# The scale of the experts' weights from sums of squares on ScalarE instead of a maximum on VectorE

**Trace summary.** The page is one execution under the profiler, slowest core; times in us unless marked ns, Lnnn a source line. Parts: engine busy times, 40 slices in busy tenths (PEclk is TensorE's granted clock), DMA queues, the critical chain, the costliest instruction groups (busy, mean ns, idle before and its releaser), DMA issues.

```text
span 904.6 us, 23195 instructions
## 1 busy us (share of the span) xinstructions
PE 800.7 (89%) x6536; PEld 691.2 (76%) x6537; DVE 608.7 (67%) x1695; ACT 367.9 (41%) x744; POOL 506.3 (56%) x505
## 2 busy tenths in 40 slices
PE   6798778688885299999999999999999999899993
PEld 5576666566664198898898898989889898789992
DVE  5789988888888664566566565566465575476652
ACT  2566656656563042333343333333333343243330
POOL 4134777877876744555555455455455464464554
PEclk9898999799585599999999999999999999999997
DMA  6254476476363632323333233223233242233221
GB/s 164 66 161 154 153 232 210 123 215 219 104 202 113 229 115 83 107 75 98 103 94 96 80 86 97 78 84 102 70 105 91 59 117 84 65 112 100 76 68 56
DMA packets 76846, 105.02 MB, mean 116 GB/s; under 512 B 20206, under 2 KB 59246, under 8 KB 76786
## 3 DMA queue, kind: packets, MB, share of 16 engines
q1 hardware_dynamic: 56434, 52.63, 21.6%
q0 software_dynamic: 19776, 50.63, 16.5%
q10 hardware_dynamic: 576, 1.07, 0.3%
HBM read 61.50 MB, written 46.45 MB: 119 GB/s over the span
## 4 chain that ended last, share of the span: by engine, by line
PE 30%; DMA 28%; issue 16%; DVE 14%; POOL 5%; ACT 3%; POOLq 1%; SPq 1%; DVEq 1%; ACTq 0%
DMA xs<-out_dram,yidx 12%; DMA out_dram<-xs,yidx 6%; PE bank L1462 5%; PE bank L1463 5%; PE bank L1464 5%; DMA wst<-in_L_ffn_W_dram 4%; PE bank L1357 3%; POOL out_dram L651 2%; PE bank L1489 2%; PE bank L1490 2%; PE bank L1491 2%; DVE wmax L1034 2%; DVE xs L1249 2%; DVE wall L1050 2%; DMA xs<-out_dram,yidx_small 2%
## 5 line engine op out<-in xcount | busy, mean ns | idle before, releaser
L1462 PE MATMUL bank<-rows,wall 128*128 128x256 f16 (+1 forms) x1136 | 300.4, 268 | 7.1 <-DVE xs L1233 7.0
L1464 PE MATMUL bank<-rows,wall 128*128 128x256 f16 (+1 forms) x1136 | 300.2, 268 | 0.0
L1463 PE MATMUL bank<-rows,wall 128*128 128x256 f16 (+1 forms) x1136 | 300.1, 268 | 0.0
L788 ACT ACTIVATE exh<-xs 128x512 f16<-128x512 f32 (+1 forms) x142 | 86.4, 609 | 325.6 <-DVE xs L1233 325.6
L651 POOL DMA_INDIRECT out_dram<-xs,yidx x128 | 129.9, 1015 | 156.5 <-DVE xs L1249 133.8
L642 POOL DMA_INDIRECT xs<-out_dram,yidx x128 | 135.8, 1061 | 80.7 <-DMA out_dram<-xs,yidx 42.6
L589 POOL DMA_INDIRECT disp<-rows,idx x128 | 134.2, 1049 | 54.6 <-issue 54.3
L1249 DVE SCALAR_TENSOR_TENSOR xs<-bank,gate,xs 128x256 f32<-128x256 f32 (+1 forms) x142 | 65.9, 470 | 146.4 <-DMA xs<-out_dram,yidx 124.5
L1489 PE MATMUL bank<-wall,exh 128*128 x540 | 147.3, 273 | 1.7 <-DVE xs L1249 0.8
L1490 PE MATMUL bank<-wall,exh 128*128 x540 | 147.3, 273 | 0.0
L1491 PE MATMUL bank<-wall,uu 128*128 x540 | 147.2, 273 | 0.0
(11 more groups left out here) (206 smaller groups left out, 1157.9 us busy)
## 6 DMA issues: line engine op xcount, KB each, us to landing
wst<-in_L_ffn_W_dram SPq DMA_DIRECT2D x24, 512.0 KB
x1s<-disp SPq DMA_DIRECT2D x36, 260.0 KB, 3.0
xs<-in_x_dram SPq DMA_DIRECT2D x16, 512.0 KB, 5.4
out_dram<-x1s SPq DMA_DIRECT2D x16, 512.0 KB, 5.4
whs<-disp SPq DMA_DIRECT2D x28, 260.0 KB
adjs<-in_adj_dram SPq DMA_DIRECT2D x16, 128.0 KB, 5.7
disp<-rows,idx POOLq DMA_INDIRECT x128, 4.4
xs<-out_dram,yidx POOLq DMA_INDIRECT x128, 2.8
```

The source lines that it names most:

```text
L1462: v.matmul(dst, hi, xh[:, k, :], start=(k == 0), stop=False)
L1463: v.matmul(dst, hi, xl[:, k, :], start=False, stop=False)
L1464: last = v.matmul(dst, lo, xh[:, k, :], start=False, stop=(k == KD - 1))
```

**Starting point.**

- median of 3 runs: 902.35 us (901.97 to 905.4)
- profiled execution, its time and its span: 906.31 us, 904.6 us
- granted TensorE clock over the span: 0.936
- busy share of the span: PE 89%, DVE 67%, ACT 41%, POOL 56%
- busy in 140 to 174 us (one pair of steps, 34 us): PE 26.8, DVE 30.3, ACT 20.3, POOL 26.5 us
- busy in 312 to 905 us (second stage, 593 us): PE 567.8, DVE 346.3, ACT 204.3, POOL 305.2 us
- chain that ended last, within 0 to 330 us: issue 12.9%, DMA of wst 10.2%, PE L1357 8.8%, DVE L1034 (wmax) 6.1%, DVE L1050 (wall) 5.0%, DMA of wtops 2.8%
- ACT L726, the high part of one matrix (128x1024): 1.14 us each, 24 of them
- ACT L717, copy of one turned block (128x512): 0.58 to 0.60 us
- ACT L711, the four exponentials of one group with their sums: 143.13 to 144.57 us: 1.44 us

**Task.**

```python
def _L0_ffn_ref(x, Wg, bg, W1, W3, W2):
    xt = x.reshape(-1, D)                       # 8192 tokens, D = 256
    logits = xt @ Wg + bg
    top_vals, top_idx = jax.lax.top_k(logits, TOP_K)
    top_probs = jax.nn.softmax(top_vals, axis=-1)
    gate_w = zeros((T, E)).at[arange(T)[:, None], top_idx].add(top_probs)
    def body(y, expert):
        w1, w3, w2, g = expert                  # 256x512, 256x512, 512x256, one of 8 experts
        h = jax.nn.silu(xt @ w1) * (xt @ w3)
        return (y + g[:, None] * (h @ w2), None)
    ...
x = x + _L0_gnn_ref(_layernorm(x), adj, L0_gnn_W, L0_gnn_a)
x = x + _L0_ffn_ref(_layernorm(x), Wg, bg, W1, W3, W2)
```

**Modification.** VectorE's maximum over the three matrices, at the end of each even step, is gone. ScalarE squares each of the three matrices with a summing output (`accum_out`), in three places of the odd step: behind the attention's exponentials of the group before, behind the first copy of the turned block, and behind the exponentials of the scores. The squares themselves go into the place in `wall` that the high part overwrites later. What SyncE spreads are the sums of squares. VectorE's `weights_scale` then has three small operations between its reduction and the one that makes the scale, not two. The first expert's squares stand at the end of a step of their own.

```diff
-            def spread_wmax(it):
-                sp.wait_ge(wmax_ready, it + 1)
-                sp.dma_start(wtop.rearrange("a (p m) -> (a p) m", p=P), wmax[:]).then_inc(wtop_stored, 16)
+            def spread_wsq(it):
+                sp.wait_ge(wsq_ready, 3 * (it + 1))
+                sp.dma_start(wtop.rearrange("a (p m) -> (a p) m", p=P), wsq[:]).then_inc(wtop_stored, 16)
                 wait_apart(sp, wtop_stored, 16 * it + 16)
...
+            def weights_squares(e, m):
+                act.wait_ge(w_loaded, 48 * (e + 1))
+                after(act, wtop_stored, 16 * e)
+                v.activation(wall[:, bass.ds(e * WE + 2 * m * WM, WM)], wst[:, m, :], ACT.Square, scale=2.0 ** -32,
+                             accum_out=wsq[:, m:m + 1]).then_inc(wsq_ready, 1)
...
                 if k % 2 == 0 and Group(q, k - 4).exists(NG):
                     gate_exp(Group(q, k - 4))
+                if k % 2 == 1 and k > 1 and here.exists(NG):
+                    weights_squares(here.pair, 0)
                 if old.exists(NG):
                     x1_turned(old, 0)
+                if k % 2 == 1 and k > 1 and here.exists(NG):
+                    weights_squares(here.pair, 1)
                 if here.exists(NG):
                     att_exp(here)
+                if k % 2 == 1 and k > 1 and here.exists(NG):
+                    weights_squares(here.pair, 2)
...
+                if k == -1:
+                    for m in range(3):
+                        weights_squares(0, m)
...
-            def weights_max(it):
-                dve.wait_ge(w_loaded, 48 * (it + 1))
-                after(dve, wtop_stored, 16 * it)
-                v.tensor_reduce(wmax[:], wst[:], AX_X, ALU.max, apply_absolute_value=True).then_inc(wmax_ready, 1)
...
-                v.tensor_reduce(wmaxa[:], wtops[:].rearrange("p q m -> p m q"), AX_X, ALU.max).then_inc(wmaxa_ready, 1)
-                dve.wait_ge(wmaxa_ready, it + 1)
-                cw.link(v.tensor_scalar(ebits[:], wmaxa[:].bitcast(I32), 0x7F800000, None, ALU.bitwise_and))
-                cw.link(v.tensor_scalar(ebf[:], ebits[:], 27.0 * 2 ** 23, None, ALU.max))
-                v.tensor_scalar(sbits[:, bass.ds(it, 1), :].rearrange("p a b -> p (a b)"), ebf[:], -1.0,
-                                268.0 * 2 ** 23, ALU.mult, ALU.add).then_inc(wscale_ready, 1)
+                v.tensor_reduce(wnorms[:], wtops[:].rearrange("p q m -> p m q"), AX_X, ALU.max).then_inc(wnorms_ready, 1)
+                dve.wait_ge(wnorms_ready, it + 1)
+                cw.link(v.tensor_scalar(ebits[:], wnorms[:].bitcast(I32), 0x7F800000, None, ALU.bitwise_and))
+                cw.link(v.tensor_scalar(ebits[:], ebits[:], 3.0 * 2 ** 23, 0.5, ALU.add, ALU.mult))
+                cw.link(v.tensor_scalar(ebits[:], ebits[:], 0x7F800000, None, ALU.bitwise_and))
+                v.tensor_scalar(sbits[:, bass.ds(it, 1), :].rearrange("p a b -> p (a b)"), ebits[:], -1.0,
+                                174.0 * 2 ** 23, ALU.mult, ALU.add).then_inc(wscale_ready, 1)
...
-                if not odd and k > 0 and here.exists(NG):
-                    weights_max(here.pair)
```

More of the change, by code:

```diff
@@ L162, in gat_moe_kernel @@
         wst = sb("wst", [P, 3, WM])
-        wmax = sb("wmax", [P, 3])
-        wmaxa = sb("wmaxa", [P, 3])
+        wsq = sb("wsq", [P, 3])
+        wnorms = sb("wnorms", [P, 3])
         wtops = sb("wtops", [P, P, 3])
@@ L167, in gat_moe_kernel @@
         sbits = sb("sbits", [P, NE, 3], I32)
-        ebf = sb("ebf", [P, 3])
         hsum = sb("hsum", [P, NE])
@@ L337, in gat_moe_kernel @@
         w_loaded = sem("w_loaded")
-        wmax_ready = sem("wmax_ready")
-        wmaxa_ready = sem("wmaxa_ready")
+        wsq_ready = sem("wsq_ready")
+        wnorms_ready = sem("wnorms_ready")
         wtop_stored = sem("wtop_stored")
@@ L435, in load_adj @@
                     .then_inc(adj_loaded[g.slot2], 16)
-            def spread_wmax(it):
-                sp.wait_ge(wmax_ready, it + 1)
-                sp.dma_start(wtop.rearrange("a (p m) -> (a p) m", p=P), wmax[:]).then_inc(wtop_stored, 16)
+            def spread_wsq(it):
+                sp.wait_ge(wsq_ready, 3 * (it + 1))
+                sp.dma_start(wtop.rearrange("a (p m) -> (a p) m", p=P), wsq[:]).then_inc(wtop_stored, 16)
                 wait_apart(sp, wtop_stored, 16 * it + 16)
-                after(sp, wmaxa_ready, it)
+                after(sp, wnorms_ready, it)
                 sp.dma_start(wtops[:].rearrange("p q m -> p (q m)"), wtop.to_broadcast([P, P * 3])).then_inc(wtop_loaded, 16)
@@ L460, in step @@
                 if scaled_here(k) and here.exists(NG):
-                    spread_wmax(here.pair)
+                    spread_wsq(here.pair)
                 if k == -1:
@@ L856, in _ @@
             c3, c4, c5, cw = (Chain(dve, chain3, 2), Chain(dve, chain4, 12), Chain(dve, chain5, 5),
-                              Chain(dve, chainw, 2))
+                              Chain(dve, chainw, 3))
             def stats1(g, j):
@@ L1105, in step @@
                     score_columns()
-                if k == -1:
-                    weights_max(0)
                 if front.exists(NG):
```

**Forecast.** The first stage's loop of the weights was taken to bound: 2.65 - 0.6 + 0.25, about 2.3 us, less 0.7 (1.6, or 0.4 in places); about 1 us over seven pairs is 7 us, so 909 us, range 887 to 919.

**Outcome.** The kernel now needs 3.3% more time.

| | before | after |
|---|---|---|
| median of 4 runs | 903.88 us | 934.12 us (927.79 to 936.83) |
| ratio to before | 1 | 1.0332 (95% interval 1.0295 to 1.0369) |
| profiled span | 904.6 us | 935.1 us |
| granted TensorE clock over the span | 0.936 | 0.909 |
| busy DVE, ACT | 608.7, 367.9 us | 584.1, 395.0 us |

The changed kernel is slower by 30 us. All of it lies in the first stage: in the chain of waits TensorE begins on the routed tiles at 312.5 us before and at 342.7 us after, and 592 us are left in both. VectorE has 24.6 us less to do, ScalarE 27.1 us more.

The account below looks back on a forecast made before the run.

Parts of the forecast that it names:

- The loop and the new wait: First stage, weights' loop: the 5 us saved on VectorE become a wait for the row; the loop grows about 1 us a pair.
- The size of the sums' lateness: ScalarE's odd step: sums ready 6.0 us after the weights land, against 3.35 for the maximum, so 2.65 us later.
- The trip: Row through HBM: 2.7 us to the read's issue, 4.1 to landing, as before; 0.6 us of slack taken off.
- The give-back: Around VectorE's low parts: 0.7 us of the loop's growth comes back, and another 1.2 us of issue in some pairs.
- The way to a faster kernel that was named: First stage: odd step's VectorE work sets the loop, 4.7 us back in seven pairs, about 870 us; chance of faster 0.32.

**Why the prediction was right in its direction and wrong in its size.**

**The cause.** The changed kernel is 3.3% slower (934.12 against 903.88 us) because each expert's sums of squares are ready 3.8 us later after the weights' load than the maximum was, and VectorE then stands waiting for the row that goes to HBM and back: 42.2 us in eight places, where it had waited 1.0 us. The norms, routing and low parts that VectorE's program has behind it wait too, and with them the next load of weights; the loop of a pair of steps grew from 33.28 to 38.23 us. With the same three squares moved together to the first place, ahead of the copy, the wait fell to 9.5 us and the time to that of the kernel before (898.7 us against 900.08 us of the kernel before beside it, ratio 0.9997, 0.9972 to 1.0023). With all work left in its place and only VectorE's wait for the row taken away, it was 898.92 us (ratio 0.9969, 0.9942 to 0.9996).

**The loop and the new wait: right.** The prediction said that what leaves VectorE turns into a wait for the row, and that the loop of the weights grows. Both were seen: the wait of 42.2 us, and 4.95 us more for a loop.

**The size of the sums' lateness: this step failed.** The prediction let the sums stand 6.0 us behind the weights' landing: three squares with their sums (4.0 us) and, between them, the durations of one copy (0.60) and four exponentials (1.44). It counted what stands between the squares as work and not as waits. In the changed kernel the five pairs took 6.8, 9.0, 7.8, 6.8 and 6.3 us from the first square's start to the last sum's end, 7.3 in the mean, though the work in it is less than was counted: the read of a sum overlaps the next square, so three squares alone take 3.2 us. The rest is waiting for others: in one pair the copy stood 3.84 us waiting for TensorE's transposes, with the second square behind it, and in other pairs the exponentials waited for VectorE's score minima, which stood behind VectorE's wait for a later group's input (2.7 and 2.0 us in two pairs). The kernel before could have warned of it: there the copies had waited 26.7 us for transposes in 17 places, up to 4.8 us, and the exponentials 29.2 us for the score minima in 11. The predicted lateness was 2.65 us a pair and the measured one 3.8.

**The trip: this step failed too, and by the most.** The prediction took over the trip of the kernel before, less 0.6 us by which the row had lain ready. From the store's issue to VectorE's reduction it was 7.5 us before and 8.7 after: 1.2 us more where 0.6 less had been counted. The row's read landed after 5.3 us in the median, not 4.1. In the five pairs SyncE issued the load of an input (512 KB) 0.6 to 1.0 us behind four of the reads, which took 7.1, 4.3, 5.9 and 6.4 us; in the kernel before it came 2.2 to 3.9 us behind, and they took 3.1 to 4.2. With the squares together in the first place the distance was 1.3 to 2.8 us, and the reads took 3.6 to 4.5. That the inputs' loads slow the read was not tried by itself, and one close read was as quick as the others, so it is likely and not shown. That the store of a 1.5 KB row takes microseconds is in line with a rule of the Trainium skill (SBUF — State Buffer, The DMA setup-cost knee): every transfer pays roughly 2 us whatever its size. Here the store took 2.1 to 3.7 us. The read, which waits for it and writes the row to all 128 partitions, took 4.3 to 7.1 us more.

**The give-back: this step failed.** The prediction took off 0.7 to 1.9 us a pair for idle time that had stood around the low parts. From the reduction to the next load it was 14.3 us before and 14.2 after, with one small operation more in it: next to nothing was given back. The rows that the prediction read belong to the pair with the longest such stretch, 15.7 us before and 14.2 after; in the other three it grew by 0.2 to 0.5 us. And VectorE was not idle in the 0.7 us (172.84 to 173.53): its two low parts ran from 172.32 to 174.80, after an idle 0.39 us. Together, about 1 us a pair was forecast, and 4.95 us were measured; over the first stage that is 30 us instead of 7. Of the 4 us missed in a loop, the trip makes 1.8, the lateness 1.1 and the give-back about 1.

**ScalarE's load: a small part.** With the squares added to the kernel before, in the same three places and to no use, the time rose by 0.64% (0.36 to 0.93), so this can stand for about 6 of the 30 us (3 to 8 by the interval). With the squares all in the first place, and with the wait for the row taken away, ScalarE had the same work and nothing was lost.

**The way to a faster kernel that was named: wrong as well.** If the 4.7 us a pair that the maximum and the wait ahead of it had taken on VectorE had come back, the time would have been 870 us by the prediction. With neither the maximum nor the wait for the row, the kernel took 898.92 us and the loop 33.25 us, as before (33.28). VectorE then waited 10.2 us for TensorE's row of scores and 9.7 us for inputs in the first stage. These waits stand where the maximum had stood; that they alone hold the loop at its length was not shown.

**What stays open.** Over the loops of the weights (from the load issued at 44 to 49 us to the one issued six loops later) TensorE's granted clock was 0.88 before and 0.80 after, 0.89 with the squares together in the first place and 0.87 without the wait for the row; single loops of the kernel before had from 0.70 to 0.95. So in these runs a lower mean clock comes with the waits and goes with them. In the pair whose weights' load was issued at 125.72 us, TensorE of the changed kernel was busy 1.04 of the 2 us from 128 to 130 us; from 132 to 140 us it was busy throughout and was granted 0.50, its lower level of 1.2 GHz, and the copy's wait of 3.84 us lies in this stretch. How much of the 3.8 us is the clock's share was not separated.

**What to carry to other kernels.**

Work that feeds a trip through HBM is better placed where its own input sets its start than among operations of the same engine that wait for others: here the change cost 3.3% with the squares spread over three places, and nothing with them put together ahead of the copy. Where operations are put between others on one engine, count the waits of those others and not just their durations; the trace of the kernel before has them. Take a term from several rounds of a loop and not from one. And before counting on relief of a busy engine, look at what else ends its next waits: here VectorE waited for inputs' loads and TensorE's scores once the 4.7 us were gone.

**What the runs showed of the hardware.**

Reading out a sum on ScalarE hardly added time between squares here: with the three squares of 128x1024 put together, the 0.19 us of a sum's read lay partly over the next square, the squares started 1.04 to 1.06 us apart, and all three with their sums took 3.23 us (157.11 to 160.34).
